# First cross attention: separate query and key products in place of folded weights, and an earlier transfer of the context

## The diff under test

The folded matrices and their high and low parts go. TensorE makes the keys of the context (`context_keys`) during the linear attention, and queries and keys of x after the norm (`queries_keys`), four heads at a time; ScalarE copies context keys, context values and queries, and VectorE copies the keys of x, overwrites absent context keys with the first key of x by a predicated copy, and rounds the joined keys for the rough scores. Scores of both attentions are made by one function from float32 queries and keys. Queries and keys of units 0 and 2, and of 1 and 3, share PSUM banks, and the score products of a unit wait for the copies out of the banks that they write. The context is requested before the weights of the linear attention; its statistics move ahead of VectorE's copy of `hT`; and one absolute sum for the ternary weights moves ahead of the last unit's queries on ScalarE.

```diff
-        fold = sb("fold", [128, UNITS[0], 4 * S])
-        t_hi, t_lo = sb("t_hi", [128, UNITS[0], 4 * S], F32R), sb("t_lo", [128, UNITS[0], 4 * S], F32R)
-        hk_hi, hk_lo = sb("hk_hi", [D, S2 + KEYS], F32R), sb("hk_lo", [D, KEYS], F32R)
-        present, c_hi = hk_hi[:, 0:S2], hk_hi[:, KEYS:]
-        h_hi, h_lo = hk_hi[:, S2:KEYS], hk_lo[:, S2:]
+        h_hi, h_lo = (sb(n, [D, S], F32R)[:] for n in ("h_hi", "h_lo"))
         wv_hi, wv_lo = sb("wv_hi", [128, 2 * BANK], F32R), sb("wv_lo", [128, 2 * BANK], F32R)
-        def after(tile, at, n):
-            return tile[:].rearrange("p u n -> p (u n)")[:, at:at + PAIRS[1] * n].rearrange("p (h n) -> p h n", n=n)
-        aq_r, ak_r = after(t_hi, 0, S), after(t_hi, PAIRS[1] * S, KEYS)
-        aq, ak = after(fold, 0, S), after(fold, PAIRS[1] * S, KEYS)
+        aq_r, ak_r = sb("aq_r", [128, PAIRS[0], S], F32R), sb("ak_r", [128, PAIRS[0], KEYS], F32R)
+        aq, ak = sb("aq", [128, PAIRS[0], S]), sb("ak", [128, PAIRS[0], KEYS])
+        after = slice(0, PAIRS[1])
...
+            load(cx[:], ctx_d, "ctx_in")
             load(lin[:], lin_d, "lin_in")
-            load(cx[:], ctx_d, "ctx_in")
             load(mrow8[:], mask_d.rearrange("k o -> o k"), "mrow_in")
-            piece(xat0, xat0_d, XAT0, "q0", "k0", "qk0_in")
-            piece(xat0, xat0_d, XAT0, "q1", "k1", "qk1_in")
+            piece(xat0, xat0_d, XAT0, "k", "k", "k0_in")
             piece(xat0, xat0_d, XAT0, "v", "v", "v0_in")
+            piece(xat0, xat0_d, XAT0, "q", "q", "q0_in")
...
-            def folds(two):
-                pe.wait_ge(s[f"qk{two}_in"], 16)
-                for i in range(4):
-                    q, k = (part(xat0, XAT0, f"{name}{two}", i * 128, 128) for name in "qk")
-                    for h, half in enumerate(halves):
-                        last = one(bank(FOLDED[two][h])[:, i * S:(i + 1) * S], q[half, :], k[half, :])
-                last.then_inc(s["at_fold"], 1)
+            def context_keys(i):
+                for p in range(4):
+                    last = one(bank(CONTEXT[i])[:, p * S2:(p + 1) * S2], part(xat0, XAT0, "k", (4 * i + p) * 128, 128), c0T[:])
+                last.then_inc(s["cx_k0"], 1)
...
-            folds(0)
+            pe.wait_ge(s["k0_in"], 16)
+            pe.wait_ge(s["cx_gain"], 2)
+            context_keys(0)
             pe.wait_ge(s["la_o"], 2)
             add_to(bank(3, D), o_T[:], part(lin, LIN, "wo")).then_inc(s["la_out"], 1)
-            pe.wait_ge(s["cx_gain"], 2)
-            folds(1)
+            pe.wait_ge(s["absent_ok"], 1)
+            context_keys(1)
...
-                def transformed(u):
-                    pe.wait_ge(s["at_fold_out"], 2 * (u // 2) + 2)
-                    if u == 3:
+                def queries_keys(u):
+                    if a == 0 and u == 0:
+                        pe.wait_ge(s["q0_in"], 16)
+                    if a == 0 and u == 1:
+                        pe.wait_ge(s["cx_k0_out"], 1)
+                        pe.wait_ge(s["cx_v0_out"], 1)
+                    for name in ("kq", "qk")[a]:
+                        out = (queries_at if name == "q" else keys_at)(u)
+                        if u >= 2:
+                            pe.wait_ge(s[f"at_{name}_out"], u - 1)
+                            pe.wait_ge(s["at_q_r" if name == "q" else "keys_ok"], u - 1)
+                        for i in range(2):
+                            last = one(out[:, i * S:(i + 1) * S], part(w, table, name, (2 * u + i) * 128, 128), hT[:])
+                        last.then_inc(s["at_" + name], 1)
+                def values():
+                    if a == 0:
                         pe.wait_ge(s["cx_v0_out"], 2)
-                    for at in range(0, 4 * S, S):
-                        last = one(bank(2 + u)[:, at:at + S], fold[:, u, at:at + S], hT[:])
-                    last.then_inc(s["at_t"], 1)
-                def queries_keys(u):
-                    for b, name in ((2, "q"), (3, "k")):
-                        for i in range(2):
-                            p = 2 * u + i
-                            last = one(bank(b + 2 * u)[:, i * S:(i + 1) * S], part(w, table, name, p * 128, 128), hT[:])
-                        last.then_inc(s["at_" + name], 1)
-                def values():
+                        pe.wait_ge(s["cx_k0_out"], 2)
+                    pe.wait_ge(s["h_hi"], 2 * a + 1)
...
-                    if a == 0:
-                        pe.wait_ge(s["at_t_hi"], u + 1)
-                    else:
-                        pe.wait_ge(s["at_q_r"], u + 1)
-                        pe.wait_ge(s["at_k_r"], u + 1)
+                    pe.wait_ge(s["at_q_r"], n + 1)
+                    pe.wait_ge(s["at_k_r"], n + 1)
                     if a == 0 and u == 2:
                         pe.wait_ge(s["te_abs"], 2)
                         mm(TOTALS, ones_f[:], wabs[:], start=True, stop=True, skip_group_check=True)
                     for i in range(2):
                         for h, half in enumerate(halves):
-                            if a == 0:
-                                at = (2 * h + i) * S
-                                q, k = t_hi[:, u, at:at + S], hk_hi[:, 0:KEYS]
-                            else:
-                                q, k = aq_r[half, 2 * u + i, :], ak_r[half, 2 * u + i, :]
-                            last = mm(bank(h)[:, i * KEYS:(i + 1) * KEYS], q, k, start=True, stop=True,
-                                      skip_group_check=True)
+                            last = mm(bank(h)[:, i * KEYS:(i + 1) * KEYS], aq_r[half, 2 * u + i, :], ak_r[half, 2 * u + i, :],
+                                      start=True, stop=True, skip_group_check=True)
...
-                def scores_0(u):
-                    b = 2 + 2 * (u % 2)
-                    pe.wait_ge(s["at_t_lo"], (2, 4, 4, 4)[u])
-                    if u == 0:
-                        pe.wait_ge(s["cx_hi"], 1)
-                        pe.wait_ge(s["cx_lo"], 1)
-                    if u >= 2:
-                        pe.wait_ge(s["at_probs"], u - 1)
-                    for i, (out, high, low) in enumerate(((bank(b, rows=slice(0, S2)), c_hi, hk_lo[:, 0:S2]), (bank(b + 1), h_hi, h_lo))):
-                        for j, (k, q) in enumerate(((high, t_lo), (high, t_hi), (low, t_hi))):
-                            mm(out, k, q[:, u, :], start=(j == 0), stop=False, skip_group_check=True)
-                        if i == 0 and u + 1 < units:
-                            guard(u + 1)
-                def scores_1(u):
+                def scores(u):
                     n, b = unit_no(a, u), 2 + 2 * (u % 2)
-                    pe.wait_ge(s["at_q_out"], u + 1)
-                    pe.wait_ge(s["at_k_out"], u + 1)
+                    copied = (3, 4, 4, 4)[u] if a == 0 else n + 1
+                    for name in ("at_q_r", "at_q_out", "at_k_out"):
+                        pe.wait_ge(s[name], copied)
+                    if a == 0:
+                        pe.wait_ge(s["keys_ok"], copied)
+                    else:
+                        pe.wait_ge(s["at_k_r"], copied)
...
-                        if a == 0:
-                            keys = (S2, S)[h]
-                            last = mm(bank(b + h, rows=slice(0, keys)), ones_r[:, 0:keys], m, start=False, stop=True,
-                                      skip_group_check=True)
-                        else:
-                            last = mm(split(bank(b + h), 2), ones_r[:], wide(m[:, 2 * h * S:2 * (h + 1) * S], 2), start=False,
-                                      stop=True, skip_group_check=True)
+                        last = mm(split(bank(b + h), 2), ones_r[:], wide(m[:, 2 * h * S:2 * (h + 1) * S], 2), start=False,
+                                  stop=True, skip_group_check=True)
...
                 for u in range(3 if a == 0 else units):
-                    (transformed, queries_keys)[a](u)
+                    queries_keys(u)
                 guard(0)
                 if a == 0:
-                    transformed(3)
+                    queries_keys(3)
                 values()
                 for u in range(units):
-                    (scores_0, scores_1)[a](u)
+                    scores(u)
...
+            dve.wait_ge(s["ctx_in"], 16)
+            V.bn_stats(cst[:], cx[:]).then_inc(s["v_link"], 1)
+            links[0] += 1
+            dve.wait_ge(s["ln_turned"], 1)
+            V.tensor_copy(hT[:], bank(0, S)).then_inc(s["h_ok"], 1)
+            dve.wait_ge(s["v_link"], links[0])
+            link(V.bn_aggr(cag[:], cst[:]))
+            V.tensor_scalar(crstd[:, 0:1], cag[:, 1:2], EPS, None, ALU.add).then_inc(s["cx_var"], 1)
...
+            dve.wait_ge(s["mrow_laid"], 1)
+            V.tensor_scalar(absent[:], MASK, -1.0, 1.0, ALU.mult, ALU.add).then_inc(s["absent_ok"], 1)
...
                 def keys(u, some=(0, 1)):
-                    dve.wait_ge(s["at_k"], u + 1)
-                    for i in some:
```

(156 more changed lines are left out.)

## The program it belongs to

```
def _L0_xattn_ref(x, latents, mask, g_x, b_x, g_l, b_l, Wq, Wkv, Wout, g_o, b_o):
    xn = layer_norm(x, g_x, b_x)                    # context, 120 rows
    ln = layer_norm(latents, g_l, b_l)              # 128 rows
    q = jnp.einsum('bnd,de->bne', ln, Wq)
    kv_in = jnp.concatenate([xn, ln], axis=1)       # 248 keys
    kv = jnp.einsum('bnd,de->bne', kv_in, Wkv)
    k, v = jnp.split(kv, 2, axis=-1)
    q, k, v = (split_heads(q), split_heads(k), split_heads(v))
    q = q * scale
    sim = jnp.einsum('bhid,bhjd->bhij', q, k)
    sim = jnp.where(full_mask[:, None, None, :], sim, max_neg)
    attn = jax.nn.softmax(sim, axis=-1)
    out = jnp.einsum('bhij,bhjd->bhid', attn, v)
    out = jnp.einsum('bne,ed->bnd', out, Wout)
    return layer_norm(out, g_o, b_o)
```

## Baseline

| what | before |
|---|---|
| time, median of 4 runs | 107.29 us (106.11, 106.11, 108.47, 109.04) |
| the profiled execution's own time | 106.2 us |
| span of its slowest core (8 cores: 103.1 to 104.6) | 104.6 us |
| TensorE matmul busy | 95.8 us, 92% of the span |
| VectorE busy | 59.3 us, 57% |
| ScalarE busy | 44.9 us, 43% |
| GpSimd busy | 26.1 us, 25% |
| granted TensorE clock, eight cores | 0.990 to 1.000 |

### One profiled run, no edit

The page is one execution under the profiler, slowest core; times in us unless marked ns, Lnnn a source line. Parts: engine busy times, 40 slices in busy tenths (PEclk is TensorE's granted clock), DMA queues, the critical chain, the costliest instruction groups (busy, mean ns, idle before and its releaser), DMA issues.

```text
span 104.6 us, 2195 instructions; the slowest of 8 cores (103.1 to 104.6 us)
## 1 busy us (share of the span) xinstructions
PE 95.8 (92%) x684; PEld 75.9 (73%) x684; DVE 59.3 (57%) x191; ACT 44.9 (43%) x98; POOL 26.1 (25%) x35
## 2 busy tenths in 40 slices
PE   4799999999999999989999999988999998989960
PEld 1386756988989899759998937958545777963760
DVE  3356667598768642635988441965552892425231
ACT  0402366678484432478981001389111436720200
POOL 2115125700008560297270031314012000002020
PEclk9999999999999999999999999999999999999996
DMA  1889999999999500000000000000000000000000
GB/s 30 139 196 255 318 312 360 333 316 333 304 374 329 240 6 0 0 0 6 3 0 0 0 0 9 0 0 0 0 0 3 6 0 0 0 0 0 6 0 25
DMA packets 2445, 10.21 MB, mean 98 GB/s; under 512 B 393, under 2 KB 898, under 8 KB 1794
## 3 DMA queue, kind: packets, MB, share of 16 engines
q1 hardware_dynamic: 2288, 9.98, 30.8%
q10 hardware_dynamic: 146, 0.09, 0.4%
HBM read 10.01 MB, written 0.07 MB: 96 GB/s over the span
## 4 chain that ended last, share of the span: by engine, by line
PE 75%; DVE 11%; issue 6%; DMA 3%; ACT 1%; POOLq 1%; POOL 1%; DVEq 0%; ACTq 0%
PE psum L330 36%; PE psum L497 5%; PE psum L552 5%; PE psum L550 5%; DMA con_sb<-con 3%; PE psum L348 3%; PE psum L668 3%; PE psum L571 2%; DVE arena L806 2%; PE psum L744 2%; PE psum L480 2%; PE psum L528 2%; DVE arena L1078 1%; PE psum L340 1%; PE psum L563 1%
## 5 line engine op out<-in xcount | busy, mean ns | idle before, releaser
L330 PE MATMUL psum<-warm_b 128*128 128x512 bf16 x70 | 18.9, 407 | 1.7 <-DVE warm_b L835 1.5
L330 PEld LDWEIGHTS psum<-warm_b 128*128 128x128 bf16 x70 | 7.0, 104 | 8.9 <-issue 4.5
L552 PE MATMUL psum<-v_l,p_l 128*128 128x65 f32 x48 | 9.3, 275 | 0.0
L1362 POOL TENSOR_TENSOR rstd<-ag,half_n 128x1 f32<-128x1 f32 x6 | 3.3, 552 | 23.4 <-DVE ag L815 18.4
L550 PE MATMUL psum<-v_c,p_c 120*128 120x65 f32 x48 | 8.9, 267 | 0.0
L330 PE MATMUL psum<-hT,moe_sb 128*128 128x128 f32 (+1 forms) x68 | 8.3, 278 | 0.0
L330 PEld LDWEIGHTS psum<-hT,moe_sb 128*128 128x128 f32 (+1 forms) x68 | 7.8, 189 | 0.1
L550 PEld LDWEIGHTS psum<-v_c,p_c 120*128 120x128 f32 x48 | 7.5, 191 | 0.4
L1177 ACT ACT_TABLE_LOAD x5 | 6.4, 1283 | 2.4 <-DVE v L850 2.4
L929 DVE TENSOR_REDUCE nmax<-psum 128x4 f32<-128x992 f32 x6 | 7.1, 1187 | 0.3 <-PE psum L480 0.2
L552 PEld LDWEIGHTS psum<-v_l,p_l 128*128 128x128 f32 x48 | 7.3, 191 | 0.0
(11 more groups left out here) (254 smaller groups left out, 223.5 us busy)
## 6 DMA issues: line engine op xcount, KB each, us to landing
xat_sb<-xat SPq DMA_DIRECT2D x4, 512.0 KB, 9.6
ret_sb<-ret SPq DMA_DIRECT2D x1, 1536.0 KB, 27.2
xat_sb<-xat SPq DMA_DIRECT2D x1, 1280.0 KB, 15.9
down_sb<-down SPq DMA_DIRECT2D x1, 1152.0 KB, 23.4
moe_sb<-moe SPq DMA_DIRECT2D x1, 1104.0 KB, 18.7
moe_sb<-moe SPq DMA_DIRECT2D x1, 1024.0 KB, 21.0
rows_sb<-rows SPq DMA_DIRECT2D x1, 648.0 KB, 12.6
ffn_sb<-ffn SPq DMA_DIRECT2D x1, 512.0 KB, 10.3
```

What stands on the lines that cost most here:

```text
L330: return mm(out, w, m, start=True, stop=True)
L552: last = mm(out, p_l[u % 2][:, at:at + S], v_l[a][:, 4 * u + j, :], start=False, stop=True, skip_group_check=True)
L1362: P.tensor_tensor(rstd[:, 0:1], ag[:, 1:2], half_n[:], ALU.pow).then_inc(s["ln_rstd"], 1)
```

## Timing with the edit

New time over old: 1.0104, so slower.

The changed kernel is slower by 1.0%: the ratio of its time to that of the kernel before is 1.0104, 95% interval 1.0052 to 1.0156, that is 107.3 to 107.6 us against 106.1 to 106.6 us.

What follows compares the result with a forecast made beforehand. TensorE was taken to bound the first cross attention while VectorE keeps up. From 106.1 us, about 1.0 us saved in units 2 and 3 was said to give 105.2, handover losses making it 105.3 us; range 103.9 to 107.2.

Steps and rivals of the forecast that it cites:

- The step that failed: Before the first cross attention's scores: context keys replace folding under the linear attention, similar in length and off the chain.
- The saving in the attention: First cross attention: 0.49 us saved a unit; units 2 and 3 keep theirs, about 1.0 us.
- The scores themselves: First cross attention: plain float32 score products take 0.90 us a unit, replacing float32r groups of 0.70 and 0.69 us.
- the subtraction and the weighing: First cross attention, each unit: both stay as before, as do the rough scores.
- The products ahead of the scores: First cross attention: they keep their count of passes, 32 of 128 columns.
- VectorE's copies in the first two units: First cross attention: copy, predicated copy and rounding, some 1.4 us together, turn the saving of units 0 and 1 into a wait.
- The context's earlier transfer: Ahead of the first cross attention: shortens nothing on the chain, since TensorE is kept busy past it.
- The way to the other side: First cross attention: copying and rounding delay first rough scores and diagonals of units 1 and 2 by 1 us each; 107.0 us.

## Looking back

### Why the prediction was wrong

**The main cause.** The forecast was 105.3 us, one microsecond faster; the kernel got 1.0% slower, 107.3 to 107.6 us. The cause is two writes of VectorE that were each held up by an instruction of GpSimd, and that cost more than the attention saved: 0.92 and 0.85 us against 0.73. The first and larger is the scaled identity ("turner") for the norm of the first cross attention, which took 1.21 us instead of 0.29 because GpSimd had begun the low parts of the value weights 0.14 us ahead of it; the second is the same write for the experts' norm, told below. With nothing changed but that GpSimd begins them after that write, the write took 0.29 us and the kernel 105.7 to 106.6 us, a ratio to the kernel before of 0.9991 (0.9956 to 1.0026). That is some 1.2 us back; 0.92 us of it is this collision, and 0.33 the slip in the retention told below. With the second write freed in the same way as well, the kernel took 104.9 to 105.7 us, a ratio of 0.9942 (0.9894 to 0.9991). The Trainium skill, "SBUF — State Buffer", section "Who interferes with whom", states that a `tensor_scalar` of VectorE can take the port pair it shares with GpSimd, and that whoever comes second blocks fully until the first is done; the trace agrees, with the write ending 0.08 us after GpSimd's first instruction of 1.27 us. By that rule the second one is delayed by one GpSimd instruction at most; here the two writes took 0.92 and 0.90 us more than the 0.29 beside instructions of 1.27 and 1.20 us.

**The step that failed.** The prediction took everything in front of the attention's scores to be as before or off the path: "folding gives its place to context keys of similar length under the linear attention, off the chain". The products stayed off the path. ScalarE's order was not as before: rounding the value weights stood behind the copies of both folded halves, at 16.06 us, and its first half stands ahead of the context keys' copies now, at 13.35 us. GpSimd's subtraction waits only for that and for its own earlier work, and its earlier work is the `rstd` for which VectorE waits as well. So it now starts 0.14 us ahead of VectorE's write, on every core, instead of 1.4 us behind it. An engine off the path had been freed to start earlier, and what it ran into was not asked. The same holds for all that lies behind the attention: the prediction put it at nothing, and it cost 0.85 us in the experts' norm and 0.33 in the retention.

**The saving in the attention** was forecast at 1.0 us (which from 106.1 gives 105.1 us, not the 105.2 in the prediction's sum) and measured at 0.73 us, from hT (the normed, transposed rows that the attention starts from) to the statistics of its output, on all cores, in each of the runs with the changed attention. The scores themselves were priced rightly, 0.89 us a unit against a forecast of 0.90. But the subtraction and the weighing, taken to be as before, gave some back in each unit: from the third scores to the third subtraction went 1.31 us instead of 1.91 (29.79 to 31.10, before 29.18 to 31.09), while the subtraction took 0.57 us instead of 0.47 until the weighing began, and the weighing 1.83 instead of 1.70. The products ahead of the scores were not as before either: the first scores started 6.42 us after hT instead of 6.17. From the second subtraction to the third 0.39 us was saved (3.70 against 4.09), from the third to the fourth, where no rough scores follow, 0.17 (3.48 against 3.65).

**VectorE's copies in the first two units** were expected to turn the whole saving there into a wait. They took about what was forecast or less (0.42 us each for copy, predicated copy and rounding), and the second subtraction came 10.34 us after hT against 10.60 before, so 0.26 us of the first units' saving stayed too, where the forecast kept none. The waits for readers of the banks are not what made the kernel slower: with all of them in place the attention was 0.73 us shorter, and with both collisions removed the kernel was the faster one, at the ratio of 0.9942 given above.

**The experts' norm** lost 0.85 us, and no part of the forecast pointed there. VectorE's write of the turner started 0.47 us after `rstd`, the 1/deviation that it needs, instead of 0.11, met GpSimd's rotary product, and took 1.19 us instead of 0.40. With GpSimd's product held back the write took 0.29 us but was late all the same; with three idle waits added to VectorE's stream it was on time and took 0.40 us. In both kernels the time from the statistics of the attention's output to hT was 4.73 us, as in the kernel before, against 5.58 after the change. So the slip of 0.37 us costs nothing by itself, because TensorE is still in products that only keep it busy when the turner is ready, late or not; it costs 0.85 us because it leads into a collision. **The retention** lost 0.33 us when GpSimd's sum started 0.46 us after its input instead of 0.14; one idle wait in GpSimd's stream took that away (15.52 to 15.20 us). These two runs show that both slips depend on which instructions stand ahead in the engine's own stream, as the added waits delay nothing. By what means they do so is open.

**The context's earlier transfer** was forecast to change nothing on the path. That held: with the old order of the two transfers the ratio was 1.0106 (1.0051 to 1.0161), against 1.0104 with the new one.

**The way to the other side** that the prediction named, copies of ScalarE and VectorE holding up the rough scores, at 107.0 us, named about the time that came and not the cause: the maxima of unit 0 started 4.12 us after hT instead of 4.99. The diagonals of units 1 and 2 did come later, 9.34 and 11.95 us after hT instead of 8.89 and 11.61, but by 0.45 and 0.34 us and not by 1 us each, and the subtractions that need them still came earlier than before.

The sum, from the stretches: +0.92 (first write) - 0.73 (attention) + 0.85 (experts' norm) + 0.33 (retention) = +1.37 us; the median core's last hT came 1.12 us later (97.38 against 96.26), the first stretch differing between cores by up to 1 us, and the time went up by 1.1 us.

### What to carry to other kernels

When an engine off the path is freed to start earlier, list what else it will now run beside, above all GpSimd beside a short VectorE write from SBUF that the whole core waits for; a wait that lets the short write go first costs nothing if GpSimd has slack. A gap of a few tenths of a microsecond between a late starter and a long GpSimd instruction is a margin that any shift in the streams can use up. Compare each stage of the two traces by its distance from its own input, on all cores, before blaming the stage that was edited. And ask of a late instruction what its reader was doing meanwhile: the turner that was merely late cost nothing, and the one that was late and then blocked cost 0.85 us.

### What the runs showed of the hardware that was not expected

- VectorE's write of 128 x 128 from SBUF took 0.29 us alone, 0.40 us beside a GpSimd instruction of 0.45 us that had just begun, and 1.21 and 1.19 us beside GpSimd instructions of 1.27 and 1.20 us. In all three cases beside GpSimd it ended 0.08 or 0.09 us after GpSimd's instruction.
- Instructions that do nothing but wait for a semaphore already complete moved another instruction's start: the experts' write from 0.47 to 0.11 us after its release, GpSimd's sum from 0.46 to 0.15 us, the same on all eight cores. With the experts' write on time, the instruction ahead of it had become late by 0.16 us. A difference of 0.3 us between two kernels can thus lie in neither's work.
- TensorE went from float32 products of 64 rows to rough scores of 64 rows 0.14 us after the last group's start (30.54 to 30.68), and to the subtraction of 128 rows 0.32 us after it (34.26 to 34.58), in the last unit, where no rough scores stand between; why is not shown:

```profile
34.26 0.39 PE L492 MATMUL psum<-aq,ak 64*128 64x128 f32 x4
34.58 0.73 PE L503 MATMUL psum<-diag,ones_r 128*128 128x512 f32 x2
```
